# Loads of x and of the identity matrix on another engine's DMA queue, in a two-block transformer kernel on 8 cores

## The chip, the cores and the metric

The kernel runs on the 8 cores of one Trainium2 chip, in two dies of four. Each core has five engines with instruction streams of their own: TensorE (PE), VectorE (DVE), ScalarE (ACT), GpSimd (POOL) and SyncE (SP). The batch of 32 sequences is split in 8, four sequences to a core, and the cores exchange nothing. The metric is the device time of one launch in microseconds, by the slowest core.

## What is computed

Two blocks of a diffusion transformer, in float32, on x (32 x 100 x 256), a condition vector per sequence (256) and a context per sequence (361 x 192). Block 0, cut to its core:

```python
mod = silu(c) @ W_ada + b_ada
sh_msa, sc_msa, sh_x, sc_x, sh_mlp, sc_mlp = split(mod, 6)
q, k, v = split(modulate(ln(x), sh_msa, sc_msa) @ W_qkv + b_qkv, 3)
x = x + attend(q, k, v) @ W_proj + b_proj
ctx = text_embed @ W_ctx + b_ctx
x = x + attend(modulate(ln(x), sh_x, sc_x) @ W_q, ctx @ W_k, ctx @ W_v) @ W_out + b_out
x = x + gelu(modulate(ln(x), sh_mlp, sc_mlp) @ W_fc1 + b_fc1) @ W_fc2 + b_fc2
```

Block 1 has the same three parts (self-attention, attention to the context, a gated network), with heads of 64 instead of 16 features, rotary position factors, a layer norm of the context, and a scale and shift that it computes from the condition without silu.

## The kernel before, in words

Everything a core needs lies in one large SBUF tensor, `arena` (line 395), in which names are views. Weights and inputs come from HBM by DMA; TensorE multiplies into three rotating PSUM banks `dense`, two `score`, two `turned` and one `features_out`.

The attention is cut into groups (four heads of a sequence in self-attention, one head in cross-attention), and every engine walks over the same slots n = -1, 0, 1, ... of a table, `TIMETABLE` (lines 123 to 274). In slot n an engine does its share of group n (scores, maximum, exponential), of groups n - 3 and n - 4 (transposing the probabilities, multiplying by the values), and then the dense steps that the table puts there. A step is written `kind/block/sequence/part`. Slot -1 is the start:

```python
  -1: st/0/1/0 silu nm/0/1/0 mod0a st/0/0/0 nm/0/0/0 st/0/3/0 st/0/2/0 t/0/a/0 r1/0/0/0 k/0/a/0 bias/0/3/0 q/0/a/0
```

- `st` (DVE lines 1038 to 1043, then POOL line 752): mean, variance and inverse root of one sequence of x. The first `st` of sequences 0 and 1 waits for the load `x_0` (line 1108), that of 2 and 3 for `x_1`.
- `silu` (ACT line 831): silu of the condition vector, waits for the load `cond`; its table load stands under the same line.
- `nm` (DVE line 1120): normalises a sequence.
- `mod0a` (TensorE line 1240 by `accumulate`, line 1210; DVE line 1051): the first third of the modulation, from `silu` and the load `wada`.
- `t` (TensorE line 1274, ACT line 881): transposes the pair of sequences 0 and 1 with the identity matrix, for which TensorE waits first (`wait_load("ident")`, line 1268), and applies shift and scale. Then the projections `k` and `q` follow (line 1210), which need the load `w0_qk`.

Each engine takes its steps in the table's order and waits by semaphores for what it needs: DVE does `st` and `nm` of sequence 1, then waits for `mod0a`, then takes sequence 0. Every load has a semaphore of its own, `loaded[name]`, which counts 16 when the load has landed.

All DMAs are issued by SP, by `load` (line 629). The first loads wait for nothing and are issued one after the other in the order of the string `LOADS` (line 113): first `wada` (512 KB), `w0_cq` (two of 128 KB), `cond` (4 KB), `cols` (biases, 30 KB), `x_1` and `x_0` (200 KB each), and four places later `ident` (64 KB). Behind them SP issues loads that wait for room or for data, and at the end the stores. ACT's stream begins with the wait for `cols` (line 987) and goes straight into its loop over slots.

Of the kernel before, what the change touches and what calls it, by code (L numbers as in the profile page):

```python
# [22 lines left out]
P = 128  # L23
CORES = 8
BATCH, N, D = 32, 100, 256
BANK = 512
SEQS = BATCH // CORES
PAIR = 2
# [3 lines left out]
C = D // P  # L32
# [16 lines left out]
ROWTILE = 64  # L49
# [57 lines left out]
def together(L, s, mlp=False):  # L107
# [3 lines left out]


LOADS = """
    wada w0_cq cond cols x_1 x_0 rows factor_k factor_ctx ident w0_qk factor_v wada_rest w0_f1 wmod w0_v cos
    w0_o ctx0_0 sin w0_f2 ctx0_1 w0_co
"""

# [260 lines left out]
def two_blocks(nc, a, out):  # L380
    plan = Schedule()
    NG = len(plan.groups)
    with ExitStack() as ctx:
# [3 lines left out]
        def sem(name):  # L387
            return ctx.enter_context(nc.semaphore(name))
# [21 lines left out]
        def carve(p, *shape):  # L410
# [6 lines left out]
        w0 = {"qkv": carve(P, C, 3 * D), "o": carve(P, C, D), "cq": carve(P, C, D), "ck": carve(KC, CC, D),  # L417
              "cv": carve(KC, CC, D), "spare": carve(P, C, D), "co": carve(P, C, D), "f1": carve(P, C, FF),
              "f2": carve(P, CF, D)}
# [10 lines left out]
        wada, wmod = carve(P, C, 12 * P), carve(P, 4, C, D)  # L430
        wctxT, wk, wv = carve(P, C, DC), carve(P, C, D), carve(P, C, D)
# [16 lines left out]
        x, xn = carve(N, SEQS, D), carve(N, PAIR, D)  # L448
# [6 lines left out]
        stage = view(v_start, P, WIDTH[1])  # L455
# [3 lines left out]
        ctxT = carve(KC, 2, CC, M)  # L459
        ctx_in, ctx_whole = view(ctx_start, MP, NM, WIDE), view(ctx_start + NM * WIDE, P, M)  # L460
        cos, sin = carve(P, M), carve(P, M)
        rows = carve(N, 3, D)
        ident, cols = carve(P, P), carve(P, sum(n for _, n in COLS))
        condT, silu_c, gain = carve(P, C, SEQS), carve(P, C, SEQS), carve(P, 2, C, SEQS)
        mods = [carve(P, 12, SEQS), carve(P, 8, SEQS)]
# [5 lines left out]
        lnc = carve(P, CC, CC + 1)  # L471
# [87 lines left out]
        def weight(L, name):  # L559
# [2 lines left out]


        loaded = {name: sem(f"{name}_loaded") for name in (
            *plan.loads, "ctx1", "stage", "lnc",
            "rows1_0", "rows1_1", "rows1_2", "w1_q", "w1_k", "w1_v", "w1_o", "w1_cq", "w1_co", "w1_f1", "w1_f2",
            *(f"ctx0_{s}" for s in range(PAIR, SEQS)))}
        x_stored, ctx_cleared, zeros_ready, cleared = (sem(n) for n in ("x_stored", "ctx_cleared", "zeros_ready", "cleared"))
# [52 lines left out]
        def turned_shape(n):  # L621

            return (N, SELF_HEADS * N) if plan.groups[n][1] == "self" else (MP, NM * N)

        with nc.Block() as block:
            @block.sync
            def _(sp):
                def load(dst, src, name):
                    sp.dma_start(dst, src).then_inc(loaded[name], 16)

                def load_context0(s):
                    if s >= 2:

                        sp.wait_ge(dense_ready, max(LIN["cv", 0, s - 2, 1], LIN["ck", 0, s - 2, CW[0] - 1]))
                    load(ctxT[:, s % 2], a["ctxT"][s], f"ctx0_{s}")

                def load_context1(s):

                    sp.wait_ge(dense_ready, LIN["ct", 1, s - 1, CC - 1] if s else context0_read)
                    whole, rest = MCH[-1]  # L640
                    for at_, width in ((0, DC), (DC, REST)):
                        tokens = a["ctx"][s, :, DC - width:DC]
                        load(ctx_in[:, 0:NM - 1, at_:at_ + width], tokens[0:whole].rearrange("(t p) d -> p t d", p=MP), "ctx1")
                        load(ctx_in[0:rest, NM - 1, at_:at_ + width], tokens[whole:M], "ctx1")

                def load_stage(i):
                    if i:

                        sp.wait_ge(pool_done, POOLS["ws", 1, 0, STAGE_PARTS * i - 1])
                    else:  # L650

                        sp.wait_ge(part_ready, plan.part_at[0, "self", 2, 0] + 1)
                    which, c = divmod(i, CC)
                    w = a["w1_" + ("ck", "cv")[which]]
                    for rows_, src in ([(slice(REST, P), w[P - KC:KC, 1]), (slice(0, REST), w[P - KC:KC, 1])] if c else
                                       [(slice(0, KC), w[:, 0]), (slice(KC, P), w[0:P - KC, 1])]):
                        load(stage[rows_], src, "stage")

                def load_affine():

                    first = sum(n for name, n in COLS[:[name for name, _ in COLS].index("lnc_w")])
                    affine = a["cols"][:, first:first + 2 * CC]
                    for rows_, c, src in ((slice(0, KC), 0, affine[0:KC, 0:CC + 1]), (slice(KC, P), 0, affine[0:P - KC, 1:CC + 2]),
                                          (slice(0, REST), 1, affine[P - KC:KC, 1:CC + 2]), (slice(REST, P), 1, affine[P - KC:KC, 1:CC + 2])):
                        load(lnc[rows_, c], src, "lnc")

                def load_bias1(i):

                    sp.wait_ge(pool_done, max(POOLS["bias", 0, s, i] for s in range(SEQS)))
                    load(rows[:, i], a["rows"][3 + i].partition_broadcast(N), f"rows1_{i}")  # L670

                def store(s):
                    sp.wait_ge(dve_done, DVES["f2", 1, s, MLP_PARTS - 1])
                    sp.dma_start(out[s], x[:, s]).then_inc(x_stored, 16)

                first = {"cond": (condT, a["condT"]), "cols": (cols, a["cols"]), "ident": (ident, a["ident"]),
                         "wada": (wada[:, :, 0:4 * P], a["wada"][:, :, 0:4 * P]),
                         "wada_rest": (wada[:, :, 4 * P:], a["wada"][:, :, 4 * P:]),
                         "w0_qk": (w0["qkv"][:, :, 0:2 * D], a["w0_qkv"][:, :, 0:2 * D]),
                         "w0_v": (w0["qkv"][:, :, 2 * D:], a["w0_qkv"][:, :, 2 * D:]),  # L680
                         "factor_ctx": (wctxT, a["wctxT"]), "factor_k": (wk, a["w0_k"]), "factor_v": (wv, a["w0_v"]),
                         "rows": (rows, a["rows"][0:3].partition_broadcast(N)), "wmod": (wmod, a["wmod"]),
                         "cos": (cos, a["cos"]), "sin": (sin, a["sin"])}
                for k in range(PAIR):
                    first[f"ctx0_{k}"] = ctxT[:, k], a["ctxT"][k]
                for k, seqs in enumerate((slice(0, PAIR), slice(PAIR, SEQS))):
                    first[f"x_{k}"] = x[:, seqs], a["x"][seqs].rearrange("b n d -> n b d")
                for name in ("o", "co", "f1", "f2"):
                    first[f"w0_{name}"] = w0[name], a["w0_" + name]
                columns = a["w0_cq"].rearrange("p c (r k n) -> p c r k n", k=2, n=ROWTILE)  # L690
                first["w0_cq"] = [(w0["cq"][:, c].rearrange("p (r n) -> p r n", n=ROWTILE), columns[:, c, :, 0]) for c in range(C)]
                for name in plan.loads:
                    for dst, src in first[name] if name == "w0_cq" else [first[name]]:
                        load(dst, src, name)
                load_bias1(0)
                load_affine()
                load_stage(0)
                load_context0(2)

                sp.wait_ge(dense_ready, max(LIN[step] for step in (("mod0b",), ("mod1",), ("foldv",), ("foldb",))))  # L700
                for name in ("q", "k", "v", "o"):
                    load(w1[name], a["w1_" + name], "w1_" + name)
                load_context0(3)

                sp.wait_ge(dense_ready, LIN["o1", 0, SEQS - 1, 0])
                load(w1["co"], a["w1_co"], "w1_co")
                load_bias1(1)
                for i in range(1, 2 * CC):
                    load_stage(i)

                sp.wait_ge(dense_ready, max(LIN["q2", 0, (2, 3), 0], context0_read))
                load(w1["cq"], a["w1_cq"], "w1_cq")
                sp.wait_ge(ctx_cleared, 1)
                load_context1(0)
                load_context1(1)

                sp.wait_ge(dense_ready, LIN["f2", 0, SEQS - 1, MLP_PARTS - 1])
                load_bias1(2)
                load(w1["f1"], a["w1_f1"], "w1_f1")
                load(w1["f2"], a["w1_f2"], "w1_f2")  # L720
                load_context1(2)
                load_context1(3)
                for s in range(SEQS):
                    store(s)
                sp.wait_ge(x_stored, 16 * SEQS)
# [87 lines left out]
            def _(act):  # L813
# [166 lines left out]
                def copy_turned(n):  # L980
                    if plan.copied[n][0] == "A":
# [2 lines left out]
                        nc.scalar.copy(probT[0:p, n % PROBS, 0:width], turned[0:p, n % TRANSPOSE_BANKS, 0:width])\  # L984
                          .then_inc(probT_ready["A"], 1)

                act.wait_ge(loaded["cols"], 16)
                for n in range(-1, plan.last + 1):
                    if 0 <= n - TURN < NG:
# [564 lines left out]
```

## Time and profile before

| what | us |
|---|---|
| launch, median of 3 runs | 507.1 (505.97 to 507.28) |
| the profiled launch | 509.82 |
| its span on the slowest core, 4 | 508.0 |
| TensorE busy on that core | 458.0 (90%) |
| ACT busy | 291.8 (57%) |
| DVE busy | 286.9 (56%) |
| POOL busy | 194.3 (38%) |

The profile shows every instruction of one launch with its start and duration, counted from the start of the core's span. It puts each wait down to the instruction or DMA that ended last for it. "SPq" stands for SP's instructions that issue DMAs. The granted clock is the share of TensorE's full clock, 2.4 GHz, that the chip allowed; it has two levels, 0.5 and 1, and rows give means of a stretch. The chain of waits is followed back from the last instruction, at each step to what released it.

### The profile page before, as it was taken

Reading aid. Unit: us, or ns where it says so; the run is one execution under the profiler, and the core shown is the slowest. Engines: PE = TensorE matmul, PEld = TensorE weight load, DVE = VectorE, ACT = ScalarE, POOL = GpSimd, SP = SyncE. Lnnn points to the kernel's source line nnn. Section 1 sums busy time; section 2 is a strip of 40 time slices with the busy share of each in tenths; the row PEclk is TensorE's granted clock in tenths of the full one; section 3 lists DMA queues with packets and bytes.
Section 4 is the critical chain, followed back from the end, with each engine's and each line's share of the span. In section 5 each row is a group of like instructions: output and inputs, shape, how many; then the busy total and the mean of one; then the engine's idle time right before and its main releaser. Section 6 shows DMA issues by size and latency. Waiting matters only on the chain.

```text
span 508.0 us, 10300 instructions; the slowest of 8 cores (490.2 to 508.0 us)
## 1 busy us (share of the span) xinstructions
PE 458.0 (90%) x3536; PEld 365.2 (72%) x3536; DVE 286.9 (56%) x730; ACT 291.8 (57%) x941; POOL 194.3 (38%) x234
## 2 busy tenths in 40 slices
PE   2579898988899989898899999889999999999997
PEld 2569786765677877576777868767777877777776
DVE  2334435555334348556597575757779785766531
ACT  1273757665446453665575754756675568775832
POOL 3101013241511038623376615835435836454200
PEclk9997979999658999999899998989999999999999
DMA  7960005705110000300100040100001000000001
GB/s 201 311 179 10 2 0 171 226 1 156 43 42 1 1 1 1 113 2 2 29 2 1 1 141 35 30 1 2 1 2 30 3 0 2 1 1 2 1 1 34
DMA packets 10958, 22.65 MB, mean 45 GB/s; under 512 B 3912, under 2 KB 7224, under 8 KB 9500
## 3 DMA queue, kind: packets, MB, share of 16 engines
q1 hardware_dynamic: 10908, 22.00, 14.8%
q8 instruction: 30, 0.49, 0.4%
q14 instruction: 20, 0.16, 0.1%
HBM read 21.58 MB, written 0.41 MB: 43 GB/s over the span
## 4 chain that ended last, share of the span: by engine, by line
PE 73%; ACT 10%; DVE 8%; issue 4%; POOL 3%; DMA 1%; SPq 0%; POOLq 0%; ACTq 0%; DVEq 0%
PE dense L1210 41%; PE score L1399 11%; PE turned L1413 10%; PE features_out L1460 8%; ACT arena L974 6%; DVE arena L1012 2%; DVE arena L1085 2%; POOL arena L764 1%; POOL arena L765 1%; DMA arena<-in_condT 1%; PE dense L1331 1%; ACT arena L881 1%; PE dense L1274 1%; DVE arena L1087 1%; ACT arena L984 1%
## 5 line engine op out<-in xcount | busy, mean ns | idle before, releaser
L1210 PE MATMUL dense<-arena 128*100 128x256 f32 (+9 forms) x928 | 208.3, 374 | 14.7 <-ACT arena L831 9.8
L1210 PEld LDWEIGHTS dense<-arena 128*128 128x128 f32 (+5 forms) x928 | 157.2, 197 | 38.0 <-DVE kc L1194 9.8
L974 ACT ACTIVATE arena<-score,arena 100x361 f32<-100x361 f32 (+1 forms) x256 | 115.1, 463 | 84.1 <-DVE arena L1012 74.8
L1012 DVE TENSOR_REDUCE arena<-score 100x1 f32<-100x361 f32 (+1 forms) x160 | 84.4, 533 | 73.5 <-PE score L1399 72.8
L764 POOL TENSOR_TENSOR arena<-arena 128x361 f32<-128x361 f32 (+1 forms) x56 | 60.0, 1072 | 81.3 <-DVE arena L1087 79.2
L1413 PEld LDWEIGHTS turned<-arena 100*121 100x121 f32 (+2 forms) x512 | 66.2, 179 | 23.2 <-issue 19.2
L1413 PE MATMUL turned<-arena 100*121 100x100 f32 (+2 forms) x512 | 82.4, 285 | 0.0
L1460 PE MATMUL features_out<-arena 121*64 121x100 f32 (+5 forms) x1024 | 61.9, 267 | 3.2 <-issue 2.1
L1460 PEld LDWEIGHTS features_out<-arena 121*64 121x64 f32 (+5 forms) x1024 | 44.3, 128 | 25.5 <-issue 20.7
L765 POOL TENSOR_TENSOR arena<-arena 128x361 f32<-128x361 f32 (+1 forms) x56 | 59.1, 1055 | 4.4
L984 ACT COPY arena<-turned 121x300 f32<-121x300 f32 (+1 forms) x79 | 33.7, 426 | 46.1 <-PE turned L1413 46.1
L1399 PE MATMUL score<-kc,q_split 64*100 64x362 f32 x384 | 50.1, 368 | 10.1 <-ACT arena L974 9.3
L974 ACT ACTIVATION_READ_ACCUMULATOR arena<-score,arena 100x1 f32 x256 | 53.7, 210 | 0.0
L752 POOL TENSOR_TENSOR arena<-arena 100x1 f32<-100x1 f32 (+1 forms) x28 | 17.1, 611 | 94.4 <-DVE arena L1043 94.1
L1085 DVE TENSOR_TENSOR arena<-arena 128x361 f32<-128x361 f32 (+1 forms) x56 | 39.5, 705 | 22.8 <-ACT arena L824 21.7
L1399 PEld LDWEIGHTS score<-kc,q_split 64*100 64x100 f32 x384 | 28.3, 171 | 21.1 <-ACT arena L974 14.8
L1020 DVE COPY arena<-turned 121x300 f32<-121x300 f32 (+1 forms) x81 | 39.0, 481 | 5.1 <-PE turned L1413 5.1
L780 POOL COPY arena<-arena 100x512 f32<-100x512 f32 (+1 forms) x24 | 13.7, 572 | 71.2 <-DVE arena L1033 36.4
L824 ACT ACTIVATE arena<-dense 128x361 f32<-128x361 f32 (+1 forms) x56 | 27.1, 489 | 21.0 <-PE dense L1210 14.3
L1210 PE MATMUL dense<-ctx_split,ck_split 128*128 128x362 f32 x160 | 35.4, 352 | 1.7 <-DVE ctx_split L1135 1.7
L1151 DVE TENSOR_TENSOR arena<-dense,arena 100x256 f32<-100x256 f32 x40 | 16.8, 419 | 35.6 <-PE dense L1210 35.5
L1210 PE MATMUL dense<-cv_split,ctx_split 128*121 128x512 f32 (+1 forms) x120 | 33.4, 410 | 0.0
(69 smaller groups left out, 431.8 us busy)
## 6 DMA issues: line engine op xcount, KB each, us to landing
arena<-in_w_f SPq DMA_DIRECT2D x4, 1024.0 KB, 12.0
arena<-in_ctxT SPq DMA_DIRECT2D x4, 270.8 KB, 11.1
arena<-in_wada SPq DMA_DIRECT2D x1, 1024.0 KB, 12.1
arena<-in_wmod SPq DMA_DIRECT2D x1, 1024.0 KB, 17.4
arena<-in_w_q SPq DMA_DIRECT2D x1, 1024.0 KB, 6.3
arena<-in_w_k SPq DMA_DIRECT2D x1, 1024.0 KB, 9.3
arena<-in_w_v SPq DMA_DIRECT2D x1, 1024.0 KB, 12.2
arena<-in_w_o SPq DMA_DIRECT2D x1, 1024.0 KB, 15.6
```

Source lines behind the costliest of these rows:

```text
L764: then_wait(nc.gpsimd.tensor_tensor(runs, runs, repeat(cos[:, 0:n], shape), ALU.mult))
L765: nc.gpsimd.tensor_tensor(dst, dst, swapped[:, ri % ROPE_SLOTS, 0:reps * n], ALU.add).then_inc(pool_done, 1)
L824: return nc.scalar.activation(dst, dense_bank(step)[:, 0:reps * n], ACT.Copy, scale=SCALE[1] if kind in ("q", "q2") else 1.0)
L974: ins = nc.scalar.activation(prob[:, n % PROBS, k * keys:(k + 1) * keys], score[0:N, n % SCORE_BANKS, k * keys:(k + 1) * keys], ACT.Exp, b ...
L984: nc.scalar.copy(probT[0:p, n % PROBS, 0:width], turned[0:p, n % TRANSPOSE_BANKS, 0:width])\
L1012: nc.vector.tensor_reduce(negmax[:, n % PROBS, 0:heads], score[0:N, n % SCORE_BANKS, 0:heads * keys].rearrange("p (h k) -> p h k", h=heads ...
L1020: nc.vector.tensor_copy(probT[0:p, n % PROBS, 0:width], turned[0:p, n % TRANSPOSE_BANKS, 0:width])\
L1085: then_wait(nc.vector.tensor_tensor(sw.rearrange("p (r n) -> p r n", n=n), dst.rearrange("p (r n) -> p r n", n=n), repeat(sin[:, 0:n], [P, ...
L1210: mm = nc.tensor.matmul(out_, stationary, moving, start=(n == 0), stop=(n == len(pairs) - 1))
L1399: mm = nc.tensor.matmul(acc, query, key, start=start, stop=stop)
L1413: mm = nc.tensor.transpose(turned[0:mn, n % TRANSPOSE_BANKS, t * N:(t + 1) * N], prob[:, n % PROBS, m0:m0 + mn], ident[0:N, 0:N])
L1460: mm = nc.tensor.matmul(acc, vals, probs, start=start, stop=stop)
```

## The change

`x_1`, `x_0` and `ident` are taken out of `LOADS` and put into a list `ACT_LOADS`, which ACT issues as the first of its instructions, ahead of its wait for `cols`. The sources, the destinations, the semaphores and the order among the three stay. The dictionary that says what each name loads moves out of SP's function, so that both can use it, and is otherwise the same.

```diff
 LOADS = """
-    wada w0_cq cond cols x_1 x_0 rows factor_k factor_ctx ident w0_qk factor_v wada_rest w0_f1 wmod w0_v cos
-    w0_o ctx0_0 sin w0_f2 ctx0_1 w0_co
+    wada w0_cq cond cols rows factor_k factor_ctx w0_qk factor_v wada_rest w0_f1 wmod w0_v cos w0_o ctx0_0 sin
+    w0_f2 ctx0_1 w0_co
 """
+ACT_LOADS = ("x_1", "x_0", "ident")
...
                 for name in plan.loads:
-                    for dst, src in first[name] if name == "w0_cq" else [first[name]]:
+                    for dst, src in first_loads[name] if name == "w0_cq" else [first_loads[name]]:
                         load(dst, src, name)
...
+                for name in ACT_LOADS:
+                    act.dma_start(*first_loads[name]).then_inc(loaded[name], 16)
                 act.wait_ge(loaded["cols"], 16)
                 for n in range(-1, plan.last + 1):
```

SP's stream, from its first instruction on, before (the loads' destinations all lie in the arena, and names behind the arrow are those of the HBM arrays: `in_condT` is cond, `in_w_cq` is w0_cq, `in_w_k` factor_k, `in_wctxT` factor_ctx, the first `in_w_qkv` w0_qk):

```order
L626 UNCONDITIONAL_BRANCH [waits barrier_Pool_Activation_PE_DVE_SP_release]
L629 DMA arena<-in_wada 128x2x512
L629 DMA arena<-in_w_cq 128x4x64 x2
L629 DMA arena<-in_condT 128x8
L629 DMA arena<-in_cols 128x60
L629 DMA arena<-in_x 100x2x256 x2
L629 DMA arena<-in_rows 100x768
L629 DMA arena<-in_w_k 128x512
L629 DMA arena<-in_wctxT 128x384
L629 DMA arena<-in_ident 128x128
L629 DMA arena<-in_w_qkv 128x2x512
```

and with the change, where line numbers are some lines higher:

```order
L644 UNCONDITIONAL_BRANCH [waits barrier_Pool_Activation_PE_DVE_SP_release]
L647 DMA arena<-in_wada 128x2x512
L647 DMA arena<-in_w_cq 128x4x64 x2
L647 DMA arena<-in_condT 128x8
L647 DMA arena<-in_cols 128x60
L647 DMA arena<-in_rows 100x768
L647 DMA arena<-in_w_k 128x512
L647 DMA arena<-in_wctxT 128x384
L647 DMA arena<-in_w_qkv 128x2x512
```

The two loads of x, behind cols, and the one of identity, ahead of w0_qk, are gone; what stands ahead of cond is the same.

ACT's stream from its first instruction on, before:

```order
L812 UNCONDITIONAL_BRANCH [waits barrier_Pool_Activation_PE_DVE_SP_release]
L831 ACT_TABLE_LOAD [waits cond_loaded]
L831 ACTIVATE arena<-arena 128x8 [waits cols_loaded]
L881 ACTIVATE arena<-dense,arena 128x100 [waits dve_done,dense_ready]
L881 ACTIVATE arena<-dense,arena 128x100 x3
```

and with the change:

```order
L814 UNCONDITIONAL_BRANCH [waits barrier_Pool_Activation_PE_DVE_SP_release]
L990 DMA arena<-in_x 100x2x256 x2
L990 DMA arena<-in_ident 128x128
L833 ACT_TABLE_LOAD [waits cond_loaded]
L833 ACTIVATE arena<-arena 128x8 [waits cols_loaded]
L883 ACTIVATE arena<-dense,arena 128x100 [waits dve_done,dense_ready]
L883 ACTIVATE arena<-dense,arena 128x100 x3
```

The three loads now stand ahead of ACT's table load, which waits for cond; all the rest of ACT's stream keeps its order.

## Rows read from the trace of the kernel before

**Rows 1.** Spans of the cores: us, and mean granted clock of TensorE

```profile
core 0: 492.8 us, clock 0.976
core 1: 506.0 us, clock 0.943
core 2: 490.5 us, clock 0.979
core 3: 501.1 us, clock 0.963
core 4: 508.0 us, clock 0.946
```

**Rows 2.** Stretch 100 to 150 us, cores 4 and 2; last three: clock, DMA share, GB/s

```profile
100.00:150.00 50.00, 44.43 (x333) 31.81 (x332) 21.12 (x50) 26.08 (x84) 15.97 (x18) 0.80 0.22 61
...
100.00:150.00 50.00, 44.33 (x414) 32.36 (x414) 26.90 (x63) 32.82 (x104) 18.47 (x21) 1.00 0.21 62
```

**Rows 3.** The page's chain that ended last, shares by engine, core 4

```profile
PE 73%; ACT 10%; DVE 8%; issue 4%; POOL 3%; DMA 1%; SPq 0%; POOLq 0%; ACTq 0%; DVEq 0%
```

**Rows 4.** The same chain in order of time, core 4: start us, us, what

```profile
2.66 5.47 DMA arena<-in_condT
...
8.21 1.28 ACT L831
...
9.81 3.56 PE dense L1210 x16
...
15.66 0.92 PE dense L1274 x4
...
16.60 1.42 ACT arena L881 x4
...
18.15 5.69 PE dense L1210 x16
```

**Rows 5.** Timeline of DVE, core 4: start us, us, what, [idle before <-releaser]

```profile
10.57 0.43 DVE L1038 BATCH_NORM_STATS2 arena<-arena 100x6 f32<-100x256 f32 x1 [1.65 <-DMA arena<-in_x]
...
13.39 0.24 DVE L1051 SCALAR_TENSOR_TENSOR arena<-dense,arena 128x8 f32<-128x8 f32 x2 [0.82 <-PE dense L1210]
```

**Rows 6.** Timeline of core 1: the table load, and the first transposes

```profile
6.94 1.28 ACT L831 ACT_TABLE_LOAD   x1 [6.94 <-DMA arena<-in_condT]
...
15.52 0.93 PE L1274 MATMUL dense<-arena 100*128 100x100 f32 x4 [3.43 <-DMA arena<-in_ident]
```

**Rows 7.** Timeline of core 3, the same two

```profile
7.45 1.28 ACT L831 ACT_TABLE_LOAD   x1 [7.45 <-DMA arena<-in_condT]
...
16.12 0.93 PE L1274 MATMUL dense<-arena 100*128 100x100 f32 x4 [3.52 <-DMA arena<-in_ident]
```

**Rows 8.** Timeline of core 2, the same two

```profile
6.37 1.28 ACT L831 ACT_TABLE_LOAD   x1 [6.37 <-DMA arena<-in_condT]
...
13.83 0.90 PE L1274 MATMUL dense<-arena 100*128 100x100 f32 x4 [2.31 <-DVE arena L1120]
```

**Rows 9.** Timeline of SP's issues, core 4: start us, us to issue

```profile
3.68 0.79 SPq L629 DMA_DIRECT2D arena<-in_x  x2
...
6.01 0.63 SPq L629 DMA_DIRECT2D arena<-in_ident  x1
```

**Rows 10.** DMA by stretches, core 4: last three are clock, DMA share, GB/s

```profile
2.00:2.50 0.50, 1.00 0.40 41
2.50:3.00 0.50, 1.00 0.62 147
...
3.50:4.00 0.50, 1.00 1.03 395
4.00:4.50 0.50, 1.00 1.12 322
4.50:5.00 0.50, 1.00 1.14 254
...
7.00:7.50 0.50, 1.00 0.67 196
7.50:8.00 0.50, 1.00 0.63 225
```

More of the change, by code:

```diff
@@ L564, in two_blocks @@
         loaded = {name: sem(f"{name}_loaded") for name in (
-            *plan.loads, "ctx1", "stage", "lnc",
+            *plan.loads, *ACT_LOADS, "ctx1", "stage", "lnc",
             "rows1_0", "rows1_1", "rows1_2", "w1_q", "w1_k", "w1_v", "w1_o", "w1_cq", "w1_co", "w1_f1", "w1_f2",
@@ L623, in turned_shape @@
             return (N, SELF_HEADS * N) if plan.groups[n][1] == "self" else (MP, NM * N)
+        first_loads = {"cond": (condT, a["condT"]), "cols": (cols, a["cols"]), "ident": (ident, a["ident"]),
+                 "wada": (wada[:, :, 0:4 * P], a["wada"][:, :, 0:4 * P]),
+                 "wada_rest": (wada[:, :, 4 * P:], a["wada"][:, :, 4 * P:]),
+                 "w0_qk": (w0["qkv"][:, :, 0:2 * D], a["w0_qkv"][:, :, 0:2 * D]),
+                 "w0_v": (w0["qkv"][:, :, 2 * D:], a["w0_qkv"][:, :, 2 * D:]),
+                 "factor_ctx": (wctxT, a["wctxT"]), "factor_k": (wk, a["w0_k"]), "factor_v": (wv, a["w0_v"]),
+                 "rows": (rows, a["rows"][0:3].partition_broadcast(N)), "wmod": (wmod, a["wmod"]),
+                 "cos": (cos, a["cos"]), "sin": (sin, a["sin"])}
+        for k in range(PAIR):
+            first_loads[f"ctx0_{k}"] = ctxT[:, k], a["ctxT"][k]
+        for k, seqs in enumerate((slice(0, PAIR), slice(PAIR, SEQS))):
+            first_loads[f"x_{k}"] = x[:, seqs], a["x"][seqs].rearrange("b n d -> n b d")
+        for name in ("o", "co", "f1", "f2"):
+            first_loads[f"w0_{name}"] = w0[name], a["w0_" + name]
+        columns = a["w0_cq"].rearrange("p c (r k n) -> p c r k n", k=2, n=ROWTILE)
+        first_loads["w0_cq"] = [(w0["cq"][:, c].rearrange("p (r n) -> p r n", n=ROWTILE), columns[:, c, :, 0]) for c in range(C)]
         with nc.Block() as block:
@@ L674, in store @@
                     sp.dma_start(out[s], x[:, s]).then_inc(x_stored, 16)
[L676 to L691, printed above, removed]
                 for name in plan.loads:
-                    for dst, src in first[name] if name == "w0_cq" else [first[name]]:
+                    for dst, src in first_loads[name] if name == "w0_cq" else [first_loads[name]]:
                         load(dst, src, name)
```

## The prediction

> **What bounds the kernel now.** I read the spans and clocks of the cores first [rows 1]: the slowest core is 4 with 508.0 us, core 1 has 506.0, core 2 only 490.5. The launch took 509.82 us, so 1.8 us lie around the span; it is 2.7 us above the median of the runs, 507.1. The spread of 18 us is no matter of the start. In the stretch from 100 to 150 us the granted clock was 0.80 on core 4 and 1.00 on core 2, and core 4 got through 333 matmuls where core 2 got through 414 in the same 50 us [rows 2]. Core 1 has nearly core 4's mean clock, 0.943 against 0.946 [rows 1]. By the mean clocks core 4 lost 0.054 x 508 = 27 us of full clock, core 2 0.021 x 490 = 10. So the time is that of a core that ran long at 1.2 instead of 2.4 GHz, and the change touches nothing of that. What the change can move is the time at which every core starts.
>
> Then the shares of the chain of waits on the page [rows 3]: 73% TensorE, and 1% DMA. The DMA share is one piece, the load of the condition vector [rows 4]. The chain in order of time tells the start [rows 4]: this load is issued at 2.66 and lands 5.47 us later, at 8.13; ACT, which waited for it, loads a table and computes silu, and TensorE starts at 9.81 with the first modulation (`mod0a`, 3.56 us). DVE adds the bias, normalises sequence 0, and TensorE transposes it at 15.66; ACT applies the modulation, and the first projection starts at 18.15. From there on the chain is TensorE's, ACT's and DVE's work. So on core 4 the start is "landing of cond, and then 7.5 us": the table load began at 8.21, the transposes at 15.66.
>
> Where are the three moved loads in this? On core 4 DVE waited for x until 10.57, and then, with sequence 1 normalised, another 0.82 us for TensorE's `mod0a`, until 13.39 [rows 5]. DVE works in order and takes sequence 0 only behind `mod0a`. So x was not what ended last, and neither was the identity matrix. On core 1 the transposes started at 15.52 and the row says that the identity matrix ended their wait; on core 3 likewise at 16.12 [rows 6, 7]. Core 1's table load began at 6.94 and core 3's at 7.45, so there cond to transpose took 8.58 and 8.67 us, where core 2 took 13.83 - 6.37 = 7.46 [rows 8]. The wait for identity costs cores 1 and 3 about 1.1 and 1.2 us, and cores 2 and 4 nothing.
>
> **What is removed from SP's queue.** Three issues: 0.79 us for the two of x, and 0.63 us for identity [rows 9]. Everything of SP behind cols is issued 0.8 us earlier, everything behind identity's old place 1.4 us earlier. Nobody waits for those: on core 4 the projection at 18.15 follows ACT's work that ends at 18.02 [rows 4], and no later DMA stands in the chain. Worth 0 on the path; the cover is TensorE's and ACT's work, and were it gone the most to win would be these 1.4 us. Cond itself is ahead of the removed issues, so its issue stays at 2.66.
>
> **What is added to ACT's queue.** The same three issues, 0.79 and 0.63 us by the same rows, some 1.5 us with the gaps, from about 0.7 to 2.2. ACT stood idle until 8.21 [rows 4], so they cost nothing there; the wait for cols and silu stand behind them and are not reached before 8. DVE's wait for x and TensorE's wait for identity keep their semaphores. x is issued at 0.7 instead of 3.68, so it lands several us sooner, and identity 4 us sooner. On core 4 that is worth 0: the 0.82 us wait for `mod0a` [rows 5] only grows. On cores 1 and 3 it takes the 1.1 and 1.2 us off.
>
> **What it does to cond.** This is the term that decides. The two x loads are 200 KB each and identity is 64 KB, 475,000 bytes together. Before, they were issued behind cond; now they are issued beside `wada` (512 KB) and `w0_cq` (2 x 128 KB), which are ahead of cond. Are the DMA engines free at that time? In the half microseconds from 2.0 to 3.0 their busy share was 0.40 and 0.62, and from 3.5 to 5.0 it was 1.03, 1.12 and 1.14 at 395, 322 and 254 GB/s [rows 10]. A 4 KB load issued at 2.66 that lands at 8.13 behind such a stretch waits for what is in front of it. So bytes put ahead of it delay it. Bounds: none, if x went wholly into idle time; and 475,000 bytes / 196 GB/s = 2.4 us by the row at 7.0, where mostly x moved [rows 10]. By the row beside it, 225 GB/s, it is 2.1 us. The idle time of the first two rows is 0.5 x 0.60 + 0.5 x 0.38 = 0.49 us, of which I give x a half or so, since its packets begin only then too. I take 2.1 - 0.3 = 1.8 us. A gain is excluded here: nothing ahead of cond in its own queue is removed.
>
> The Trainium skill (DMA: Bandwidth & Descriptors, "Issuing engines are not separate DMA queues") says that DMAs issued by different engines run on the same 16 DMA engines and interleave, so that issuing from several saves only the issuing time. That rule speaks against the change; no row of before has two queues at work, so the trace neither confirms nor denies it. The same page ("Why a DMA increments its semaphore by 16 and not by 1") has a transfer over 100 partitions on 10 of the 16 engines; the trace agrees in so far as the rate was 196 and 225 GB/s while x moved against 395 before it. If all of x sat on 10 engines ahead of cond, it would delay cond by the full 2.1 us there.
>
> **The sum.** Every us of cond goes through silu, `mod0a` and the norm to the first transposes. Core 4: +1.8. Core 1: +1.8 - 1.1 = +0.7. These two were the slowest, 2.0 us apart, and which of such cores ends last depends on its clock. I take the middle, +1.3 us: 509.8 becomes 511.1 for the profiled execution, and 507.1 becomes **508.4** for the median.
>
> **The rivals.**
> (1) *x rides beside the weights for nothing.* The two idle rows and the ramp (41, 147, then 395 GB/s) speak for it, the shares above 1 behind them against it. Cond lands as before; cores 1 and 3 gain 1.1 us, core 4 none: between 506.0 and 507.1, say 506.5.
> (2) *The two queues hinder each other more than their bytes say*, in SP's own issuing too, which now runs while ACT issues 1.5 us of loads. Cond is then issued up to 1.5 us later on top of 1.8 to 2.4 us of transfer: +3.3 to +3.9 on core 4, 510 to 511. It decides from the point where SP's third issue no longer begins at 2.66. Against it: no row of before shows an issue held up this early.
> (3) *The order of the start changes which cores meet the low clock.* A core that loses as core 4 did between 100 and 150 us is some 15 us later than core 2; if fewer, or worse, such cores come up, the time moves by more than the start does. I see no reason why an offset of 1 to 2 us should favour one side, and give 504.5 to 506 and 510 to 511 equal parts.
> (4) *The loads do not move in time at all*, because x and identity still wait behind `wada` in the DMA engines. Then cond is delayed little, cores 1 and 3 keep their wait, and the time stays at 507.1.
>
> **How the numbers follow.** Forecast 508.4 (507.6 to 509.3, by a delay between 1.0 and 2.4 us): 0.50. Rival 1 0.20, rival 2 0.12, rival 3 0.10, rival 4 0.08. A measurement can tell about 0.3%, or 1.5 us, from no change. Faster by over that, below 505.6: half of rival 3 and the lucky part of rival 1, 0.12. Slower by over that, above 508.6: a little less than half of the forecast, rival 2, and half of rival 3, together 0.38. The rest, 0.50, is within it. The range is 505.4 to 510.4: it holds the forecast and rivals 1 and 4, and leaves out the outer parts of 2 and 3.
>
> **What would show it.** In the profile of the changed kernel: x and identity issued on ACT's queue from 0.7 us; cond still issued at about 2.66 but landing at 9 to 10 instead of 6.4 to 8.1; DVE's first statistics starting near 7 and then waiting for `mod0a` for 2 us or more; no core whose transposes wait for identity; cond to transposes 7.5 us on every core; the first transposes between 16 and 17.5 on all cores. It is wrong if cond lands where it did (rival 1), if SP's issue of cond comes later (rival 2), or if the spans move by several us while the first transposes do not (rival 3).

## The result, and the profile after

The changed kernel is slower. Over 20 runs its median was 511.31 us, that of the kernel before 508.0 us in the same comparison (the three runs shown earlier had given 507.1). In some launches, whatever the kernel, the cores of one die show a lower granted clock and take some per cent longer; all ratios below, and the spans in the last table, leave these launches out, and the median of the 14 others of the changed kernel is 510.8 us. Their ratio to those of the kernel before is 1.0054, with a 95% interval of 1.0031 to 1.0077: plus 2.7 us (1.6 to 3.9), where plus 1.3 had been forecast.

Spans and clocks of the cores after, for the slowest, two neighbours and one of the fastest:

```profile
core 0: 501.4 us, clock 0.966
core 1: 505.0 us, clock 0.956
core 2: 494.3 us, clock 0.976
core 3: 508.7 us, clock 0.946
```

The slowest core is now 3, and again it is one with a mean clock of 0.946, as core 4 had before [rows 1]. Between 100 and 150 us core 3 shows what core 4 showed before [rows 2]:

```profile
100.00:150.00 50.00, 44.24 (x342) 31.81 (x342) 21.27 (x49) 28.26 (x88) 16.62 (x19) 0.81 0.26 81
```

342 matmuls at a clock of 0.81, so that part is the same loss on another core. To compare without it, take the cores that hardly met the low clock: core 2 had 490.5 us at 0.979 before, 494.3 at 0.976 after.

The chain that ended last, in order of time, on core 3 (start us, us, what):

```profile
2.64 7.43 DMA arena<-in_condT
...
10.14 1.28 ACT L833
...
11.75 3.56 PE dense L1214 x16
...
17.60 0.92 PE dense L1278 x4
...
18.54 1.42 ACT arena L883 x4
...
20.09 5.29 PE dense L1214 x16
...
119.31 9.35 DMA arena<-in_w_ck
```

Against [rows 4]: cond is issued at the same time, 2.64, but takes 7.43 us to land, where core 4 took 5.47. Behind it, up to the first projection, every piece starts at the same distance: table load to transposes is 17.60 - 10.14 = 7.46 us, as on cores 2 and 4 before, and transposes to projection 20.09 - 17.60 = 2.49 us, as on core 4. The load of `w_ck` at 119.31, for which ACT waited 1.7 us, did not stand in core 4's chain before. But ACT waited for it before, too: on six cores by up to 1.9 us (0.8 in the mean of the eight), after by up to 2.8 (1.2, and 1.0 in a second profile). So a few tenths of a us of the step at most can come from there.

Core 2 in its timeline, to be held against [rows 8] (start us, us, what, idle before and its releaser):

```profile
0.74 0.93 ACTq L990 DMA_DIRECT2D arena<-in_x  x2
...
1.69 0.45 ACTq L990 DMA_DIRECT2D arena<-in_ident  x1
...
2.65 0.50 SPq L647 DMA_DIRECT2D arena<-in_condT  x1
...
9.83 1.28 ACT L833 ACT_TABLE_LOAD   x1 [9.83 <-DMA arena<-in_condT]
10.04 0.24 DVE L1194 TENSOR_SCALAR ctx_split<-arena 128x2 fp32r<-128x2 f32 x2 [8.10 <-DMA arena<-in_cols]
...
10.47 0.42 DVE L1042 BATCH_NORM_STATS2 arena<-arena 100x6 f32<-100x256 f32 x1
...
15.02 0.24 DVE L1055 SCALAR_TENSOR_TENSOR arena<-dense,arena 128x8 f32<-128x8 f32 x2 [2.56 <-PE dense L1214]
...
17.29 0.90 PE L1278 MATMUL dense<-arena 100*128 100x100 f32 x4 [2.31 <-DVE arena L1124]
```

The three loads are issued by ACT while it has nothing else to do, within 1.5 us, and they hold nobody up by that. x is there before DVE asks for it: the first statistics wait for nothing of their own. But DVE then waits 2.56 us for TensorE, and TensorE started late, because ACT got cond at 9.83 instead of 6.37. The transposes come at 17.29 instead of 13.83.

Over all cores, the mean of the table load's start, which follows the landing of cond within 0.1 us, went from 7.2 (6.4 to 8.2) to 10.2 us (9.1 to 12.0), and that of the first transposes from 15.1 to 17.7. So cond is 3.1 us later, the waits for identity and x (0.45 us in the mean of the eight cores) are gone, and 2.6 us are left. The time moved by 2.7, with an interval of 1.6 to 3.9, so little or nothing is won back or lost again in the 490 us behind the start.

How did the DMA engines fare while cond was waiting? The last three columns are clock, DMA share and GB/s, as in [rows 10]. First three stretches of core 4 before, next to those of [rows 10], then core 3 after, then core 2 after:

```profile
5.00:5.50 0.50, 1.00 0.93 159
5.50:6.00 0.50, 1.00 0.46 56
6.00:6.50 0.50, 1.00 1.00 103
...
3.00:3.50 0.50, 1.00 0.89 295
...
5.00:5.50 0.50, 1.00 0.45 52
5.50:6.00 0.50, 1.00 0.18 55
...
3.50:4.00 0.50, 1.00 1.03 369
```

Core 3 after reached 295 GB/s at most in these stretches and fell to 52 and 55 between 5 and 6 us, with cond still on its way until 10.07. That is no mark of the second queue: core 4 before fell to 56 GB/s too, and core 2 after reached 369. In both kernels the mean share of the engines was under a half for some time while cond was waiting, so cond did not wait for one full stream that all engines carried evenly.

The bytes moved up to the landing of cond on core 2, by queue (1 is SP's, 10 is ACT's: packets, MB, share of 16 engines), before (6.29 us) and after (9.75 us):

```profile
q1 hardware_dynamic: 1669, 0.88, 68.3%
...
q1 hardware_dynamic: 1917, 1.46, 54.9%
q10 hardware_dynamic: 564, 0.48, 19.9%
```

The moved loads are 0.48 MB, but about 1.05 MB more went by until cond was there: SP's own queue, too, got through 0.58 MB more, of loads that are issued behind cond, partly just because the time is longer. In the packets of the trace this can be followed, since at the start only cond has packets of 32 bytes, 128 of them. The means over eight cores and two profiles of each kernel are:

| | before | after | difference |
|---|---|---|---|
| first packet of cond starts, us | 5.0 | 6.6 | 1.6 |
| last packet of cond starts, us | 6.4 | 9.0 | 2.6 |
| cond landed, us | 7.0 | 10.0 | 3.0 |
| MB started ahead of the last packet | 0.87 | 1.59 | 0.72 |

So about half of the delay, 1.6 us, falls on cond's first packet already; 1.0 us more is that its packets are spread over 2.4 us instead of 1.4, and 0.4 us lies between the last packet and the landing.

### The profile page after: what moved, and what is told of

Read it like the earlier page. It is cut to its first block, busy times and chain, and to the rows that moved or that the text cites. A ratio compares the mean times of both kernels' runs of the same rounds, so it can differ in the third digit from the quotient of the medians.

```text
span 508.7 us, 10300 instructions; the slowest of 8 cores (493.8 to 508.7 us)
## 1 busy us (share of the span) xinstructions
PE 457.3 (90%) x3536; PEld 364.5 (72%) x3536; DVE 286.9 (56%) x730; ACT 293.0 (58%) x941; POOL 194.1 (38%) x234
## 4 chain that ended last, share of the span: by engine, by line
PE 70%; ACT 10%; DVE 8%; issue 4%; POOL 3%; DMA 3%; SPq 1%; ACTq 0%; POOLq 0%; DVEq 0%
PE dense L1214 40%; PE score L1403 11%; PE turned L1417 10%; PE features_out L1464 7%; ACT arena L976 5%; DVE arena L1016 2%; DMA arena<-in_w_ck 2%; DMA arena<-in_condT 1%; POOL arena L766 1%; DVE arena L1089 1%; POOL arena L767 1%; ACT arena L883 1%; PE dense L1335 1%; PE dense L1278 1%; SPq L647 1%
## 5 line engine op out<-in xcount | busy, mean ns | idle before, releaser
L1214 PE MATMUL dense<-arena 128*100 128x256 f32 (+9 forms) x928 | 206.0, 371 | 16.8 <-ACT arena L833 11.7
L1214 PEld LDWEIGHTS dense<-arena 128*128 128x128 f32 (+5 forms) x928 | 155.0, 194 | 41.1 <-DVE kc L1198 11.7
L1403 PE MATMUL score<-kc,q_split 64*100 64x362 f32 x384 | 49.2, 362 | 10.2 <-ACT arena L976 9.3
L754 POOL TENSOR_TENSOR arena<-arena 100x1 f32<-100x1 f32 (+1 forms) x28 | 17.1, 611 | 93.9 <-DVE arena L1047 93.5
L826 ACT ACTIVATE arena<-dense 128x361 f32<-128x361 f32 (+1 forms) x56 | 27.1, 489 | 19.5 <-PE dense L1214 12.8
```

The costliest lines, as they stand in the source:

```text
L826: return nc.scalar.activation(dst, dense_bank(step)[:, 0:reps * n], ACT.Copy, scale=SCALE[1] if kind in ("q", "q2") else 1.0)
L1214: mm = nc.tensor.matmul(out_, stationary, moving, start=(n == 0), stop=(n == len(pairs) - 1))
L1403: mm = nc.tensor.matmul(acc, query, key, start=start, stop=stop)
```

## The experiments

Two theories were put against each other. **A**: cond is late because of the bytes that share the DMA engines with it ahead of its landing, whichever queue they come from. **B**: two queues at work, or a load on ACT's queue as such, cost something beyond the bytes. The edits are shown against the changed kernel, cut with "...". Each run was compared with the kernel before, run on the same chip. The comparisons of times are wide, since one core with more or less of the low clock moves a run by several us, so three more measures stand in the table below: the start of ACT's table load, which is within 0.1 us of cond's landing where ACT is not busy issuing loads, and the first transposes (means over 8 cores of one profile), and the median span of the cores that had a granted clock of 0.975 or more. Of the profiles of the experiments only the first 30 us are used; the granted clock was 1.00 in the first 16 us of every core.

**x and identity first, on one queue.**

```diff
-    wada w0_cq cond cols rows factor_k factor_ctx w0_qk ...
+    x_1 x_0 ident wada w0_cq cond cols rows factor_k factor_ctx w0_qk ...
-ACT_LOADS = ("x_1", "x_0", "ident")
+ACT_LOADS = ()
```

> All loads on SP's queue, as before, but x_1, x_0 and ident are issued first, ahead of wada, w0_cq and cond. Theory A (what delays cond is the bytes that are in front of it, whichever queue brings them): cond lands near 10 us as in the changed kernel (mean of cores 10.2 there, 7.15 before), and the time is 2 to 3 us above before. Theory B (two queues at work hinder each other beyond their bytes, and that is what made the delay 3.1 us where bytes alone were put at 1.8): here cond lands near 9.0 at most and the time is 1 to 1.5 us above before. SP issues 1.5 us of loads ahead of cond here, so its issue moves to about 4.2; that is hidden as long as cond waits for the bytes.

Measured: 511.58 us, ratio 1.0145 (1.0031 to 1.0258); cond 9.9 us. The rows of core 2:

```profile
0.74 0.79 SPq L646 DMA_DIRECT2D arena<-in_x  x2
...
1.98 0.67 SPq L646 DMA_DIRECT2D arena<-in_wada  x1
...
3.88 0.50 SPq L646 DMA_DIRECT2D arena<-in_condT  x1
...
10.18 1.28 ACT L832 ACT_TABLE_LOAD   x1 [10.18 <-DMA arena<-in_condT]
...
17.64 0.90 PE L1277 MATMUL dense<-arena 100*128 100x100 f32 x4 [2.31 <-DVE arena L1123]
```

ACT issues nothing, there is one queue, and cond lands as late as in the changed kernel (10.18 against 9.83 on this core), where B had expected 9.0 at most. Cond is issued 1.2 us later here, which could be a rival cause of its own, but that did not decide: its first packet started at 6.9 us in the mean, 2.9 behind its issue, where 1.0 was enough with nothing ahead (small loads first, below). The bytes ahead are the same as in the changed kernel, and so is the delay. Theory B falls as the main cause.

**Identity alone on ACT's queue.**

```diff
-ACT_LOADS = ("x_1", "x_0", "ident")
+ACT_LOADS = ("ident",)
```

with x in its old place in SP's list.

> Only the identity matrix (64 KB) is issued by ACT, x stays in its place on SP's queue. Theory A: cond is delayed by 64/464 of the 3.1 us, some 0.4 us, to a mean of 7.6, and no core's transposes wait for identity, which four cores did (by up to 1.2 us): the time stays within 0.5 us of before. Theory B: a second queue at work is what costs, so cond lands near 8.5 to 9 and the time is 1 us or more above before.

Measured: 509.18 us, ratio 1.0009 (0.9947 to 1.007); cond 8.0 us, first transposes 15.5. No core's transposes waited for identity. Cond came 0.8 us later, twice A's 0.4 but short of the 1.3 to 1.9 that B would need, so the run lies between the theories, nearer to A. The delay ate the gain: the first transposes are 0.4 us later than before. Why 64 KB cost 0.8 us stays open.

**x alone on ACT's queue**, `ACT_LOADS = ("x_1", "x_0")`, identity in its old place.

> Only x_1 and x_0 (400 KB) are issued by ACT, identity stays on SP's queue. Theory A: cond is delayed by 400/464 of 3.1 us, 2.7 us, to a mean of 9.8; the transposes start 8.4 us less 0.9 behind cond's landing on every core, since identity is issued earlier too. Theory B: the same delay as in the changed kernel, 3.1 us.

Measured in one profile: cond 9.6 us, transposes 17.1 and 7.5 us behind the table load on every core. A had 9.8 and B 10.2; both are near, and A nearer. There are only two times, 509.0 and 552.3 us, and nothing is read from them.

**ACT's three loads behind cond.**

```diff
+                act.wait_ge(loaded["cond"], 16)
                 for name in ACT_LOADS:
                     act.dma_start(*first_loads[name]).then_inc(loaded[name], 16)
```

> As the changed kernel, but ACT waits for cond's landing before it issues x_1, x_0 and ident. Theory A (bytes in front of cond): cond has in front of it what it had before and lands near 7.2 us (mean), though the same three loads are on ACT's queue; x is issued at about 7 instead of 3.7 and lands 3 to 4 us later than before, so now x ends last: first transposes 2 to 4 us later than before, time 1.5 to 4 us above before. Rival (a load on ACT's queue costs in itself): cond lands near 10 us here too.

Measured: 523.49 us, ratio 1.0287 (1.0221 to 1.0353). Core 4 in its timeline:

```profile
2.66 0.51 SPq L646 DMA_DIRECT2D arena<-in_condT  x1
...
6.68 0.95 ACTq L990 DMA_DIRECT2D arena<-in_x  x2
...
7.67 0.42 ACTq L990 DMA_DIRECT2D arena<-in_ident  x1
...
8.18 1.28 ACT L832 ACT_TABLE_LOAD   x1 [8.18 <-issue]
...
25.36 0.43 DVE L1042 BATCH_NORM_STATS2 arena<-arena 100x6 f32<-100x256 f32 x1 [17.81 <-DMA arena<-in_x]
```

ACT issues x as soon as cond is there, at 6.7 to 8.0, mean 7.1: cond lands where it did before. That rules out only that something in the program's form holds cond up, since ACT's queue was empty until cond had landed; it does not tell A from B. But x, issued at 6.68, is there only at 25.36. That is no 3 to 4 us later than before but 15. By then SP has issued some 3 MB of weights, of which about a third had moved. From 8 to 25 us the two queues (1 is SP's, 10 is ACT's: packets, MB, share of 16 engines) did

```profile
q1 hardware_dynamic: 1523, 4.65, 88.8%
...
q10 hardware_dynamic: 556, 0.47, 10.0%
```

ACT's queue moved its 0.47 MB beside 4.65 MB of the other queue; its packets are 0.8 KB in the mean, the other's 3 KB. So a queue of its own gave x no right of way here. Whether the size of its packets is the reason was not tested.

**x spread over more engines.**

```diff
-                    act.dma_start(*first_loads[name]).then_inc(loaded[name], 16)
+                    dst, src = first_loads[name]
+                    for rows_ in (slice(0, 96), slice(96, N)) if name[0] == "x" else (slice(0, P),):
+                        act.dma_start(dst[rows_], src[rows_]).then_inc(loaded[name], 16)
...
-                            dve.wait_ge(loaded[f"x_{s // PAIR}"], 16)
+                            dve.wait_ge(loaded[f"x_{s // PAIR}"], 32)
```

> As the changed kernel, but each load of x is cut into 96 and 4 partitions. By theory A with the load spread by partitions, a load over 100 partitions sits on 10 of 16 DMA engines and its bytes count there 1.6-fold; cut so, 96 partitions spread over all 16, and cond lands 0.6 to 1.2 us sooner than the 10.2 of the changed kernel, at 9.0 to 9.6. If how the load is spread does not matter, cond stays at 10.2 or comes later, for two more issues.

Measured: 510.73 us, ratio 1.0061 (1.0022 to 1.01); cond 9.7 us. A quarter to half a us sooner than the changed kernel's 10.2 and 10.0. Cond's packets are spread over 1.8 us here instead of 2.4, but the first starts 0.2 us later. Cutting x so takes off a small part of the delay, less than the 0.6 to 1.2 us that were expected.

**Small loads first, one queue.**

```diff
-    wada w0_cq cond cols rows factor_k factor_ctx w0_qk ... w0_co
+    cond cols wada x_0 ident x_1 w0_qk rows factor_k factor_ctx ... w0_co w0_cq
-ACT_LOADS = ("x_1", "x_0", "ident")
+ACT_LOADS = ()
```

> One queue (SP), in the order cond, cols, wada, x_0, ident, x_1, w0_qk, rows, ..., with w0_cq last of all (it is first read near slot 14). Theory A: cond lands near 3 us, wada near 5.5 to 6, and x_0, with only wada in front, near 7.5 to 8.5: first matmul at 6, first transposes at 11.5 to 12 against 15.1 before and 17.7 in the changed kernel. The time is 3 us (0.6%) below before. Rival (the start is absorbed later, so that what is won there is lost again): the transposes come sooner, the time stays.

Measured: 507.42 us against 508.35, ratio 1.0011 (0.9962 to 1.006). Core 0:

```profile
0.74 0.41 SPq L646 DMA_DIRECT2D arena<-in_condT  x1
...
1.67 0.66 SPq L646 DMA_DIRECT2D arena<-in_wada  x1
...
2.54 1.28 ACT L832 ACT_TABLE_LOAD   x1 [2.54 <-DMA arena<-in_condT]
...
6.36 3.54 PE L1213 MATMUL dense<-arena 128*128 128x4 f32 x16 [6.36 <-DMA arena<-in_wada]
...
12.21 0.90 PE L1277 MATMUL dense<-arena 100*128 100x100 f32 x4 [2.31 <-DVE arena L1123]
```

With nothing ahead of it cond lands 1.6 to 1.7 us after its issue, where it took 3.6 to 5.5 before (mean 4.4). TensorE now waits for `wada`, and the mean of its start is 7.4, not the 6 that was expected: on the eight cores `wada` took 4.6 to 6.7 us from issue to landing (mean 5.6), where it took 4.1 to 5.6 before (4.9), although only cond and cols were in front. What is different is that cond and cols stand in front and x_0 right behind. With w0_cq last (below), where nothing is in front and x comes behind cond and cols, it took 4.8; which of the two slows it is open. The first transposes come at 13.3, 1.8 us sooner than before. The time itself, with an interval that holds 1, was not shown to fall by the 3 us that were expected.

**cond first on ACT's queue**, `ACT_LOADS = ("cond", "cols", "x_1", "x_0", "ident")`, SP with `wada`, `w0_cq` and the rest.

> ACT issues cond, cols, x_1, x_0, ident; SP the rest, with wada first. Theory A: cond has nothing in front of it and lands near 3 to 4 us; TensorE then waits for wada, which shares the engines with x and lands near 7 to 8 us, so the first matmul is at 7.5 to 8.5 instead of 8.0 to 9.8, and the first transposes at 13.5 to 14.5 instead of 15.0 on average: the time is 0.5 to 1.5 us below before and 3 to 4 us below the changed kernel. Theory B: wada too is held up by the two queues, beyond 9 us, and the time is no better than before.

Measured: 510.19 us, ratio 0.9993 (0.9941 to 1.0044), with the spans at a high clock 1.9 us longer (table). Core 5:

```profile
3.31 1.28 ACT L832 ACT_TABLE_LOAD   x1 [3.31 <-DMA arena<-in_condT]
...
6.16 3.54 PE L1213 MATMUL dense<-arena 128*128 128x4 f32 x16 [6.16 <-DVE kc L1197]
12.58 0.43 DVE L1041 BATCH_NORM_STATS2 arena<-arena 100x6 f32<-100x256 f32 x1 [6.37 <-DMA arena<-in_x]
...
16.75 0.90 PE L1277 MATMUL dense<-arena 100*128 100x100 f32 x4 [7.05 <-DVE arena L1123]
```

TensorE starts at 7.4 in the mean, a little sooner than the 7.5 to 8.5 that A expected, and `wada` lands 6.0 to 8.2 us into the run, not beyond 9 as B had it, with both queues at work. On core 5 the last thing that TensorE waited for was DVE's padding of `kc`, which waits for cols. But now x ends last: it is issued from 1.64 on, and DVE gets it at 12.58. That was not foreseen. Its first packet started at 5.6 us in the mean and its last at 12.3, where in the changed kernel, issued 0.9 us sooner, it had 1.8 and 7.5. So it came behind and beside more of SP's stream, as in the run with ACT's loads behind cond. The transposes come at 17.4, no better than the changed kernel's 17.7.

**w0_cq last**, the kernel before otherwise.

> The kernel before with one thing changed: w0_cq (256 KB in 1024 pieces of 256 bytes) is issued last instead of ahead of cond. It prices what stands ahead of cond without x and without a second queue. If the price is by bytes, at the 155 GB/s that the changed kernel showed (475,000 bytes in 3.06 us), cond lands 262,000 bytes / 155 GB/s = 1.7 us sooner, at 5.4 us; if it is by bytes at the 225 GB/s of the forecast, 1.2 us sooner; if it is by the number of pieces (1024 of w0_cq against 528 of x and ident), more than 3 us sooner.

Measured: 506.74 us against 508.17, ratio 0.9987 (0.9955 to 1.002); cond 5.8 us, 1.3 sooner: 262,000 bytes at 200 GB/s, in spite of 1024 small pieces. Cond is also issued 1.2 us sooner, but that is not what won: its first packet started 2.6 us behind its issue, where 1.0 is enough with nothing ahead. The first transposes come at 13.7, 1.4 us sooner. So a price by pieces alone, which would have given more than 3 us, is refuted. The time itself is not shown to be lower, as the interval holds 1.

**x in half pieces**, each x load of the changed kernel cut by columns:

```diff
...
+                    for half_ in (slice(0, P), slice(P, D)) if name[0] == "x" else (slice(0, P),):
+                        act.dma_start(dst[..., half_], src[..., half_]).then_inc(loaded[name], 16)
...
-                            dve.wait_ge(loaded[f"x_{s // PAIR}"], 16)
+                            dve.wait_ge(loaded[f"x_{s // PAIR}"], 32)
```

> The changed kernel with each load of x cut by columns into two, so that 400 KB move in 800 pieces of 512 bytes instead of 400 of 1024, by four issues instead of two. If cond's delay is priced by bytes, it stays at a mean of 10.2; if by pieces, x's part of the delay grows, by up to 2.5 us for twice the pieces, and cond lands between 11 and 12.7.

Measured: 513.05 us, ratio 1.0067 (1.0009 to 1.0125); cond 10.9 us. The same bytes in 400 more pieces delay cond by another 0.8 us, a third of what a price by pieces alone would give, and more than the 0.2 us by which the means of two profiles of one kernel differ. Cond's first packet starts at 6.5 as in the changed kernel, but its packets are spread over 3.3 us instead of 2.4. The price is mostly by bytes, with a part for pieces.

**x_0 alone on ACT's queue.**

> Only x_0 (200 KB) is issued by ACT; x_1 and identity stay on SP. By bytes: 200 of 464 KB, cond 1.3 us later than before, at a mean of 8.4. DVE's first statistics (sequence 1, in x_0) do not wait for x any more, so the first transposes come 7.5 us behind the table load or wait for identity.

Measured in one profile: cond 8.0 us, 0.9 later for 205,000 bytes, where 8.4 was expected; one core of eight still waited for identity. The second 200 KB cost more than the first: both together cost 2.5 us.

**Both kernels again.** The expectations were for the spread of one profile to the next.

> The kernel before once more, for the spread of the landings between executions: cond's mean over the cores within 0.4 us of 7.2, the first transposes within 0.5 us of 15.1. Larger differences would say that the shifts of 0.4 to 0.8 us read from single profiles are not to be trusted.

> The changed kernel once more, for the spread of its landings: cond's mean over the cores within 0.5 us of 10.2, so that the delay against before is 2.6 to 3.6 us. If it came to less than 2.3, the 1.8 forecast would be within the spread.

Measured: before cond 7.1 and transposes 15.0 (first profile 7.2 and 15.1); after 10.0 and 17.5 (10.2 and 17.7). The means of eight cores repeat to 0.2 us.

| kernel | table load behind cond, us | first transposes, us | span at clock 0.975 or more, us (cores) |
|---|---|---|---|
| before | 7.2 / 7.1 | 15.1 / 15.0 | 492.0 (76) |
| changed | 10.2 / 10.0 | 17.7 / 17.5 | 494.5 (35) |
| x first, one queue | 9.9 | 17.3 | 494.8 (12) |
| x cut in 96 and 4 partitions | 9.7 | 17.2 | 494.0 (11) |
| x in half pieces | 10.9 | 18.4 | 495.5 (16) |
| ident alone on ACT | 8.0 | 15.5 | 492.6 (14) |
| cond first on ACT | 3.4 | 17.4 | 493.9 (26) |
| w0_cq last | 5.8 | 13.7 | 490.6 (9) |
| small first, one queue | 2.4 | 13.3 | 490.4 (18) |

In the kernel with cond first on ACT's queue cond landed at 2.5 us; the table load came at 3.4 because ACT was still issuing loads until 3.2.

The last column follows the one before it: in these kernels whatever moves the first transposes moves the span by the same amount, within half a us or so (for the changed kernel 2.5 and 2.5; for w0_cq last -1.4 and -1.4; for small loads first -1.8 and -1.6). This is why the start was worth looking at in a kernel of 500 us, and by that measure the two versions at the bottom, with 9 and 18 cores, beat both kernels. By their times they are not proven faster than before, their intervals hold 1; against the changed kernel they stand about 4 us lower in span.

## Why the prediction missed

The direction was forecast, and that the bytes beside `wada` and `w0_cq` delay cond; the size was not: 508.4 us and a range up to 510.4, against 511.31. Of the 2.9 us between, 0.9 are the level of the kernel before, which was 508.0 in this comparison instead of 507.1, and 0.6 the distance of the median of all runs from that of the runs in the ratio. The other 1.4 are the step, plus 2.7 us instead of 1.3. Added to 507.1 the measured step would have given 509.8, inside the range; it was still twice the forecast.

- *What bounds the kernel*: held. Slowest again is a core with the low clock between 100 and 150 us, and the spans at a high clock moved with the start, by 2.5 us.
- *What is removed from SP's queue, worth 0*: nothing was seen to gain. What it leaves out is that the loads behind cond, issued sooner, can be under way when cond's last packets are not.
- *What is added to ACT's queue, worth 0 on ACT; x sooner, hidden by `mod0a`*: held on the path. One detail missed: DVE's first statistics did not start near 7 but between 9.7 and 12.7, since DVE does its padding first and that waits for cols, which lands right behind cond. The wait for `mod0a` was still 2.5 us, so this cost nothing. No core waited for identity and cond to transposes was 7.5 us on every core, as said; cond landed between 9.0 and 12.0 and the transposes came between 16.5 and 19.5, both beyond the 9 to 10 and 16 to 17.5 that were given as signs.
- *What it does to cond: "I take 2.1 - 0.3 = 1.8 us", with 2.4 as the upper bound*: **this is the term that failed.** It measured 3.0 us by two profiles of each kernel, above even the bound. The working took one rate, 225 GB/s, for the 475,000 bytes, and gave 0.3 us back for idle time, as if cond were delayed by one shift for all of its packets. For the first of them that was nearly right, 1.6 us. The term that it put at nothing is the distance from the first packet to the landing, which grew by 1.4 us: the packets of cond are spread over 2.4 us instead of 1.4, and 0.4 us more lie behind the last one. Meanwhile SP's loads from behind cond went ahead, so that 0.72 MB more were started before the last packet, not 0.475. Taking x in 96 and 4 partitions brought the spread to 1.8 us, and half pieces to 3.3, so how x is cut has a part in it; which of the 16 engines held up the last packets the trace does not tell, and why the spread grows stays open. In bytes per us the price is not one number: 0.8 us for identity alone (80 GB/s), 2.5 for both x (165), 1.3 for w0_cq (200), 0.9 for x_0 (230).
- *The sum, the middle between cores 4 and 1*: the form was right. With 3.0 us of delay and 0.45 us of waits saved in the mean of the cores, it gives 2.55, and the first transposes moved by 2.6 and 2.4 us in the two pairs of profiles.
- *Rivals*: x riding for nothing (1) and loads that do not move (4) are refuted by the landing of cond; issues that hinder each other (2) by SP's issue of cond at 2.63 to 2.66 on all cores. Its time, 510 to 511, was nearly what came out, by chance and for another reason: the same delay appears with one queue. A small cost of the second queue beyond the bytes is not excluded, as identity alone came out between the theories. A shift in which cores meet the low clock (3) is there from run to run, and the spans at high clock show that it did not make the difference.
- *The rule of the Trainium skill* (DMA: Bandwidth & Descriptors, "Issuing engines are not separate DMA queues"), that loads of several issuing engines run on the same 16 DMA engines: the runs agree, as cond's table load came at 9.9 us with one queue and at 10.2 and 10.0 with two. By another rule of that page of the Trainium skill ("Why a DMA increments its semaphore by 16 and not by 1"), a load over 100 partitions uses 10 engines and one over 96 uses 16, so an estimate from it is that cutting x to 96 and 4 partitions would take off up to 40% of x's share, some 1 us of 2.5. The run gives at most 0.5.

## What to carry to other kernels

Find the first wait of the chain at the start and ask what is issued ahead of that load, on any queue: a 4 KB load behind 768 KB took 3.6 to 5.5 us from issue to landing, with nothing in front 1.6 to 1.7. Putting later loads onto an idle engine's queue takes none of their bytes away; it puts them beside the load that matters. Order the loads by when they are first read, small and urgent ones first, and push big ones that are read late (here w0_cq, worth 1.4 us at the first transposes, though no gain in the time was shown) to the end, and do it before thinking about a second queue.

## What the runs showed that was not expected

- A load on the second queue behind a full first queue is very late: x, 400 KB, issued at 6.7 us, was there at 25.4, while SP's queue moved 4.65 MB; in another run, issued at 1.6, it was there at 12.6.
- A load can wait for its last packets longer than for its first: the 128 packets of cond started within 1.4 us of each other before, within 2.4 after, and loads that were issued behind it on the same queue went past it meanwhile.
- The price of extra bytes in flight at the start lay between 80 and 230 GB/s, depending on which load it was, while the engines reached 395 GB/s in the best half microsecond of the same stretch.
